# The first products of a feed-forward layer issued in the last slots of the softmax layer ahead of it

## The chip, the cores and the metric

The kernel is one launch on one NeuronCore of a Trainium2 chip. The metric is the device time in microseconds of one execution. The engines that the text speaks of are PE (TensorE: matrix products and transposes), ACT (ScalarE), DVE (VectorE) and POOL (GpSimd); each works through a queue of its own in order, and they wait for one another by semaphores.

## The reference

Twelve layers on a tensor of 4 batches x 256 tokens x 512 features in fp32: four kinds of attention, each with a feed-forward layer of its own kind before and behind it. In short:

```python
x = x + 0.5 * L0_ffn(ln(x));  x = x + L0_attn(ln(x));  x = x + 0.5 * L0_ffn(ln(x))
x = x + 0.5 * L1_ffn(ln(x));  x = x + L1_attn(ln(x));  x = x + 0.5 * L1_ffn(ln(x))
x = x + 0.5 * L2_ffn(ln(x));  x = x + L2_attn(ln(x));  x = x + 0.5 * L2_ffn(ln(x))
x = x + 0.5 * L3_ffn(ln(x));  x = x + L3_attn(ln(x));  x = x + 0.5 * L3_ffn(ln(x))
# L0_ffn: h = 2*relu(s0 * x @ (+-1));  h = 2*relu(s1 * h' @ (+-1));  s2 * h' @ (+-1)
# L2_ffn: x @ W.T + bias + (a low-rank product for some batches);  L3_ffn: x @ (W*scale).T
# L0_attn (causal, 8 key heads), L2_attn (not causal), L3_attn (causal): softmax attention, 32 heads of 16
# L1_attn: a chunked state-space form with decays, not softmax
```

`ln` is a layer norm over the features without weights.

## The kernel before

The whole `x` stays in SBUF. The layers are numbered 0 to 11 and named in `LAYERS`: `l0f l0a l0f l1f l1a l1f l2f l2a l2f l3f l3a l3e`. Each layer goes through the 4 batches b in order. Operands are split into a high and a low part (fp32r), so that a product of 512 features is 12 matmuls of 128x512 for one half (128 tokens) of a batch: 4 blocks of features times 3 combinations of parts. The order on each engine is the order in which the code is written for it; nothing reorders it.

**The softmax layers** (1 `l0a`, 7 `l2a`, 10 `l3a`) are a software pipeline over slots from -6 to 77; one batch has 16 slots. In slot s (0 to 63) PE issues the first score products (`first`, into PSUM banks 2 and 3, of which DVE takes the maxima, line 1366), in slot s+6 the second score products (`second`, lines 1870 and 1873, into banks 0 and 1, of which ACT takes the exponentials, line 1019), and every second slot the products with the values (`values`, line 1908, 16 small matmuls, into bank 6). In the causal layers masks are written into banks 0 and 1 ahead of `second` (line 1890). Around these stand works on banks 4, 5 and 7 (`extras`): projections, transposes, and the output products. The next exponentials of a bank can't start before the last are read, so PE and ACT alternate. Slots 64 to 69 are the last that have exponentials; they have no first scores. In slot 64 PE transposes the last maxima (line 1812), in slot 67 and behind slot 70 blocks of the context (line 1818; in `l0a`, slot 66 has four transposes of a weight of another layer too, line 1805), then the context itself (line 1829), and in slots 76 and 77 it issues the output products of the last batch (line 1673, 26 matmuls with bias, 24 without). DVE adds them to `x` (line 1475). In slots 52 and 53 the input of the next layer's batch 0 has been normed, transposed and split into `xT(0)`.

**The feed-forward layers behind them** (2 `l0f`, 8 `l2f`, 11 `l3e`). PE first waits for the last residual of the softmax layer (`res`). The norm of batch 1 is a chain that starts at that point too: DVE moments (lines 1253 to 1260), POOL a Newton root (lines 784 to 791), ACT `centre` and `scaled` (lines 949, 958), PE transposes (`norm_T`, line 1689), ACT and DVE split them (lines 939 and 1229). In all three `norm_T` stands between products of batch 0 on PE:

```python
for t in range(TT):                       # ffn, on PE
    E.need("xT", t - 1)
    terms = rows(u, t, w, 0, DIM, bias)
    if kind == "l2f":
        if t == 0:
            norm_T(l, b)                  # waits for the norm of batch b + 1
            E.need("tm", 1)
        terms += [...]                    # 3 low-rank terms
    E.sig(product(PS[:, 2 * u + t, :], terms), "out")
    if t == 0 and kind != "l2f" and has_norm(l, b):
        norm_T(l, b)
```

In `l2f` a low-rank product (`lt`, 12 matmuls of 128x256, banks 4 and 5) stands ahead of `norm_T`. In `l0f`, `hidden(b, 0)` is 32 matmuls of 128x256 and stands ahead of `norm_T`; ACT evicts it by lines 977 and 978, in its queue behind `scaled`.

Of the kernel before, what the change touches and what calls it, by code (L numbers as in the profile page):

```python
# [17 lines left out]
ACT = mybir.ActivationFunctionType  # L18
# [3 lines left out]
P = 128  # L22
BATCH, SEQ, DIM = 4, 256, 512
KT = DIM // P
TT = SEQ // P
HEADS, HD = 32, 16
# [10 lines left out]
LAYERS = ["l0f", "l0a", "l0f", "l1f", "l1a", "l1f", "l2f", "l2a", "l2f", "l3f", "l3a", "l3e"]  # L37
# [78 lines left out]

FIRST_SLOT, LAG, LAST_SLOT = -6, 6, 78
CLOADS = 160
WEIGHT_SLOTS = {18: 0, 32: 1, 49: 2, 66: 3}


# [43 lines left out]
def work_bank(c, *w):  # L165

    return (4, 5, 7)[c["nth"][w] % 3]


def out_slot(b):  # L170
# [61 lines left out]
def build(nc, dram, out, chains):  # L232
    ctx = ExitStack()
    with ctx:
# [158 lines left out]
        scl = col(4)  # L393
# [18 lines left out]
        def xT(slot, s):  # L412
            return xT01[:, slot, s] if slot < 2 else xT23[:, slot - 2, s]
# [517 lines left out]
        def _(act):  # L931
# [36 lines left out]
            def l0f(l):  # L968

                def hidden(b, m):  # L970
                    full, raw_, hi = (("h1", "h1r", "h1h"), ("h2", "h2r", "h2h"))[m]
                    E.to(l, b)
                    for j in range(2):
                        E.need(full, j + 1)
                        raw = hraw[:, m, j * 512:(j + 1) * 512]
                        E.need(("h1l", "h2l")[m], j - 1)
                        E.sig(act.activation(raw, PS[:, 2 * m + j, :], ACT.Relu, scale=scl[:, m:m + 1]), raw_)
                        E.sig(act.activation(hid[:, m, 0, 2 * j:2 * j + 2, :].rearrange("p k t -> p (k t)"), PS[:, 2 * m + j, :], ACT.Relu,
                                             scale=scl[:, m:m + 1]), hi)

                first_norm(l)
                for b in range(BATCH):
                    if has_norm(l, b):
                        scaled(l, b)
                    hidden(b, 0)
                    E.to(l, b)
                    ln_hi((b + 1) % 2)
                    next_norm(l, b)
                    hidden(b, 1)
# [211 lines left out]
        def _(dve):  # L1201
# [31 lines left out]
            def add_res(b, banks, factor):  # L1233
                for t in range(TT):
                    E.need("out", t + 1)
                    xs = x[:, xt(b, t), :]
                    if factor is None:
                        ins = dve.tensor_tensor(xs, PS[:, banks[t], :], xs, ALU.add)  # L1238
                    else:
                        ins = dve.scalar_tensor_tensor(xs, PS[:, banks[t], :], factor, xs, ALU.mult, ALU.add)  # L1240
                    E.sig(ins, "res")
# [59 lines left out]
            def ffn(l):  # L1301
                first_norm(l)
                for b in range(BATCH):
                    if LAYERS[l] == "l2f":
                        E.to(l, b)
                        E.need("lr", 1)
                        E.need("lh", 1)
                        E.sig(dve.tensor_tensor(lin[1], lraw, f32(lin[0]), ALU.subtract), "tm")
                    next_norm(l, b)
                    if (l, b) == (3, BATCH - 1):  # L1310
                        moments(l + 1, 1)
                    E.to(l, b)
                    if has_norm(l, b):
                        ln_lo((b + 1) % 2)
                    add_res(b, (2 * (b % 2), 2 * (b % 2) + 1), 0.5)

            def signs(m):

# [340 lines left out]
        def _(pe):  # L1659
# [7 lines left out]
                        ins = pe.transpose(PS[:, 6 + t, k * P:(k + 1) * P], xn[:, t, k * P:(k + 1) * P], ident)  # L1667
                    E.sig(ins, "lnT")

            def product(dst, terms, last=True):  # L1670

                for i, (a, b_) in enumerate(terms):
                    ins = pe.matmul(dst, a, b_, start=(i == 0), stop=(i == len(terms) - 1), skip_group_check=True)  # L1673
                return ins

            def rows(slot, t, w, c0, n, bias=None, ks=KT):

                r = [(xT(slot, a)[:, k, t * P:(t + 1) * P], w[b_][:, k, c0:c0 + n])
                     for k in range(ks) for a, b_ in ((0, 0), (1, 0), (0, 1))]
                return r + ([(ones65[0:65, :], bias[0:65, :])] if bias is not None else [])  # L1680
# [11 lines left out]
            def l0f(l):  # L1692

                def hidden(b, m):
                    if l == 0 and b == 0:
                        pe.wait_ge(S["wdq"], m + 1)
                    E.to(l, b)
                    for ft in range(KT):
                        src = (lambda k, s: xT(b % 2, s)[:, k, :]) if m == 0 else (lambda k, s: hid[:, 0, s, k, :])
                        ins = product(PS[:, 2 * m + ft // 2, (ft % 2) * SEQ:(ft % 2 + 1) * SEQ],  # L1700
                                      [(w0f[m][:, k, ft * P:(ft + 1) * P], src(k, s)) for k in range(KT) for s in range(2)])
                        if ft % 2:
                            E.sig(ins, ("h1", "h2")[m])

                def output(b):
                    E.to(l, b)
                    if l == 0 and b == 0:
                        pe.wait_ge(S["wdq"], 3)
                    E.need("h2l", 2)
                    E.need("res", 0)  # L1710
                    for t in range(TT):
                        E.sig(product(PS[:, 4 + t, :], [(hid[:, 1, s, k, t * P:(t + 1) * P], w0f[2][:, k, :])
                                                        for k in range(KT) for s in range(2)]), "out")

                for b in range(BATCH):
                    E.to(l, b)
                    E.need("xT", 0)
                    if b == 0:
                        E.need("res", 0)
                    hidden(b, 0)  # L1720
                    norm_T(l, b)
                    if b:
                        output(b - 1)
                    E.to(l, b)
                    E.need("h1l", 2)
                    hidden(b, 1)
                output(BATCH - 1)

            def ffn(l):
                kind = LAYERS[l]  # L1730
                w = {"l1f": w1f, "l2f": w2f, "l3f": w3f, "l3e": w3f}[kind]
                bias = {"l1f": bias_l1f, "l2f": bias_l2f, "l3f": None, "l3e": None}[kind]
                for b in range(BATCH):
                    u = b % 2
                    E.to(l, b)
                    E.need("res", 0 if b == 0 and LAYERS[l - 1] not in FFN else -2)
                    if kind == "l2f":
                        E.need("xT", 0)
                        E.sig(product(PS[:, 4 + u, 0:SEQ], [(wla[a][:, k, :], xT(u, s)[:, k, :])
                                                            for k in range(KT) for a, s in ((0, 0), (1, 0), (0, 1))]), "lt")  # L1740
                    for t in range(TT):
                        E.to(l, b)
                        E.need("xT", t - 1)
                        terms = rows(u, t, w, 0, DIM, bias)
                        if kind == "l2f":
                            if t == 0:
                                norm_T(l, b)
                                E.to(l, b)
                                E.need("tm", 1)
                            terms += [(lin[a][:, t * P:(t + 1) * P], wlb[b_][:, 0, :]) for a, b_ in ((0, 0), (1, 0), (0, 1))]  # L1750
                        E.sig(product(PS[:, 2 * u + t, :], terms), "out")
                        if t == 0 and kind != "l2f" and has_norm(l, b):
                            norm_T(l, b)

            def softmax(l):
# [158 lines left out]
                for slot in range(FIRST_SLOT, LAST_SLOT):  # L1914
                    if slot % 2 == 0 and 8 <= slot <= 70:
                        values((slot - 8) // 2)
                    if c["causal"]:
                        masked(slot)
                    if LAG <= slot < LAG + 64:
                        second(slot - LAG)  # L1920
                    if 0 <= slot < 64:
                        first(slot)
                    for what, b, k in extras(c, slot):
                        if what == "p":
                            project(b, k)
                        elif what == "c":
                            stacked(b, k)
                        elif what == "r":
                            outputs(b, k)
                        else:  # L1930
                            turned(what, b, k)

            def l1a(l):
                pe.wait_ge(S["winS"], 1)
# [223 lines left out]
```

## Time and profile before

| | |
|---|---|
| runs, us | 2106.23, 2111.92, 2111.93 (median 2111.92) |
| profiled execution, us | 2104.62, its span 2102.9 |
| PE | 1932.1 us busy, 92% of the span |
| DVE, ACT, POOL | 1275.8 (61%), 1038.9 (49%), 724.0 (34%) us busy |
| mean granted clock of PE | 0.937 of full speed |

Busy is the time in which an engine had an instruction under way; a wait is told beside the instruction that it delays. The granted clock is given as a share of the full 2.4 GHz; it has two levels, 1.00 and 0.50 (1.2 GHz), and a number between is a mean over a stretch.

### The profile page before, as it was taken

Reading aid. Unit: us, or ns where it says so; the run is one execution under the profiler, and the core shown is the slowest. Engines: PE = TensorE matmul, PEld = TensorE weight load, DVE = VectorE, ACT = ScalarE, POOL = GpSimd, SP = SyncE. Lnnn points to the kernel's source line nnn. Section 1 sums busy time; section 2 is a strip of 40 time slices with the busy share of each in tenths; the row PEclk is TensorE's granted clock in tenths of the full one; section 3 lists DMA queues with packets and bytes.
Section 4 is the critical chain, followed back from the end, with each engine's and each line's share of the span. In section 5 each row is a group of like instructions: output and inputs, shape, how many; then the busy total and the mean of one; then the engine's idle time right before and its main releaser. Section 6 shows DMA issues by size and latency. Waiting matters only on the chain.

```text
span 2102.9 us, 37537 instructions
## 1 busy us (share of the span) xinstructions
PE 1932.1 (92%) x14840; PEld 1540.0 (73%) x14840; DVE 1275.8 (61%) x2554; ACT 1038.9 (49%) x1848; POOL 724.0 (34%) x1033
## 2 busy tenths in 40 slices
PE   5789998899999999999999999878999979899997
PEld 5666665777888888788878887666777747777765
DVE  6665673555566666666666665454656624776753
ACT  3424443554556555665665655543455534254542
POOL 6899990750232322222222225265000325100001
PEclk8967898988999999999999999989999969899998
DMA  3000000201112111212121212011000101000001
GB/s 113 27 2 2 2 3 2 77 8 36 41 58 54 61 41 51 61 51 61 51 61 51 61 51 56 16 52 60 1 2 2 41 28 44 1 3 2 2 2 41
DMA packets 45677, 72.47 MB, mean 34 GB/s; under 512 B 4768, under 2 KB 14112, under 8 KB 45504
## 3 DMA queue, kind: packets, MB, share of 16 engines
q1 hardware_dynamic: 35248, 52.05, 8.0%
q10 hardware_dynamic: 9776, 17.44, 3.2%
q8 instruction: 119, 1.95, 0.4%
q0 software_dynamic: 480, 0.60, 0.1%
q14 instruction: 54, 0.44, 0.1%
HBM read 67.44 MB, written 2.23 MB: 33 GB/s over the span
## 4 chain that ended last, share of the span: by engine, by line
PE 81%; DVE 6%; POOL 4%; issue 4%; ACT 3%; DMA 2%; POOLq 0%; SPq 0%; ACTq 0%; DVEq 0%
PE PS L1673 50%; PE PS L1908 4%; PE PS L2029 4%; PE PS L1796 4%; PE PS L1870 3%; PE PS L1852 3%; PE PS L1964 3%; PE PS L1890 2%; PE PS L1689 1%; PE PS L2040 1%; DVE small L1366 1%; PE PS L2041 1%; PE PS L2043 1%; PE PS L1818 1%; ACT fa L1019 1%
## 5 line engine op out<-in xcount | busy, mean ns | idle before, releaser
L1673 PE MATMUL PS<-wC,xT 128*128 128x256 f32 (+2 forms) x1776 | 305.2, 327 | 13.3 <-POOL bias_attn L759 6.9
L1019 ACT ACTIVATE fa<-PS 128x384 f32<-128x384 f32 (+1 forms) x384 | 181.6, 526 | 231.4 <-PE PS L1873 230.1
L1673 PEld LDWEIGHTS PS<-wC,xT 128*128 128x128 f32 x1776 | 260.6, 200 | 39.2 <-issue 15.9
L1366 DVE TENSOR_REDUCE small<-PS 128x3 f32<-128x384 f32 (+1 forms) x384 | 213.3, 598 | 79.9 <-PE PS L1852 78.0
L659 POOL CAST wC<-stage 128x512 fp32r<-128x512 f32 x97 | 63.1, 651 | 402.3 <-PE PS L1673 231.0
L1673 PE MATMUL PS<-wC 128*128 128x512 f32 x768 | 190.9, 405 | 10.1 <-POOL wC L862 10.1
L862 POOL TENSOR_TENSOR wC<-fa,wC 128x512 fp32r<-128x512 f32 x64 | 85.3, 1353 | 302.8 <-ACT wC L1137 302.7
L1673 PEld LDWEIGHTS PS<-wC 128*128 128x128 f32 x768 | 145.4, 191 | 57.5 <-issue 20.8
L1673 PE MATMUL PS<-xT,wC 128*128 128x256 f32 x1152 | 150.6, 290 | 2.2 <-issue 2.2
L1673 PEld LDWEIGHTS PS<-xT,wC 128*128 128x128 f32 x1152 | 142.7, 193 | 9.6 <-issue 9.6
L1673 PE MATMUL PS<-rt,wC 128*128 128x256 f32 x1152 | 149.7, 288 | 0.0
L1673 PEld LDWEIGHTS PS<-rt,wC 128*128 128x128 f32 x1152 | 141.5, 192 | 7.8 <-issue 7.8
L784 POOL TENSOR_SCALAR small<-small 128x2 f32<-128x2 f32 x34 | 7.6, 225 | 382.9 <-DVE small L1260 342.5
L660 POOL TENSOR_TENSOR wC<-stage,wC 128x512 fp32r<-128x512 f32 x97 | 127.1, 1310 | 7.9
L1673 PE MATMUL PS<-xT,wA 128*128 128x256 f32 x928 | 126.2, 293 | 3.1 <-DVE x L1475 1.7
L1673 PEld LDWEIGHTS PS<-xT,wA 128*128 128x128 f32 x928 | 117.3, 194 | 12.3 <-issue 8.8
L823 POOL TENSOR_SCALAR dq<-dq,small 128x512 f32<-128x512 f32 x60 | 122.7, 2044 | 6.1
L1602 DVE SCALAR_TENSOR_TENSOR fa<-PS,small,fa 128x128 f32<-128x128 f32 x384 | 102.2, 343 | 31.6 <-PE PS L2029 28.7
L1796 PE MATMUL PS<-ident,fa 128*128 128x128 f32 x704 | 109.7, 305 | 12.4 <-DVE fa L1421 12.4
L1673 PE MATMUL PS<-rt,wA 128*128 128x256 f32 x832 | 115.3, 297 | 5.9 <-DVE rt L1278 5.9
L1673 PEld LDWEIGHTS PS<-rt,wA 128*128 128x128 f32 x832 | 107.1, 198 | 15.2 <-issue 7.7
L1238 DVE TENSOR_TENSOR x<-PS,x 128x512 f32<-128x512 f32 x64 | 44.2, 691 | 107.6 <-PE PS L1673 107.6
(266 smaller groups left out, 3884.6 us busy)
## 6 DMA issues: line engine op xcount, KB each, us to landing
fa<-scratch_G ACTq DMA_DIRECT2D x66, 256.0 KB, 4.3
stage<-in_w_l1a_q SPq DMA_DIRECT2D x32, 256.0 KB, 3.2
stage<-in_w_l1a_g SPq DMA_DIRECT2D x32, 256.0 KB, 2.9
stage<-in_w_l1a_o SPq DMA_DIRECT2D x32, 256.0 KB, 2.9
stage<-in_w_l1a_kv SPq DMA_DIRECT2D x17, 256.0 KB, 3.1
stage<-in_w_l2a SPq DMA_DIRECT2D x12, 256.0 KB, 2.7
stage<-in_w_l3a SPq DMA_DIRECT2D x12, 256.0 KB, 2.7
x<-in_x SPq DMA_DIRECT2D x4, 512.0 KB, 9.6
```

Source lines behind the costliest of these rows:

```text
L659: E.link(e.tensor_copy(hi, staged(slot, ch)))
L660: e.tensor_tensor(lo, staged(slot, ch), f32(hi), ALU.subtract).then_inc(wprep[slot], 1)
L823: E.link(pool.tensor_scalar(dqtmp, idx[:, ot, :], float(c), lut[:, ot, c:c + 1], ALU.is_equal, ALU.mult))
L862: E.sig(pool.tensor_tensor(fcol(1, c), lrs[:, c * 512:(c + 1) * 512], f32(fcol(0, c)), ALU.subtract), "fl")
L1019: E.sig(act.activation(V.pt[:, 2 * (i % 2) + j, 0:cols], PS[:, j, 0:cols], ACT.Exp, scale=c["scale"]), "pt")
L1366: E.sig(dve.tensor_reduce(nm[:, o_ % 2, 0:n, h:h + 1].rearrange("p t h -> p (t h)"), PS[:, 2 + j, 0:384 if c["causal"] else 512].rearrange ...
L1602: ins = dve.scalar_tensor_tensor(lM[:, j * 512 + at:j * 512 + at + P], PS[:, bank, at:at + P], w, d, ALU.mult, ALU.mult)
L1673: ins = pe.matmul(dst, a, b_, start=(i == 0), stop=(i == len(terms) - 1), skip_group_check=True)
L1796: ins = pe.transpose(PS[:, bank, n * P:(n + 1) * P], stack[:, t, 2 * pair:2 * pair + 2, :].rearrange("p h c -> p (h c)"), ident)
L1852: ins = pe.matmul(PS[:, 2 + j, at:at + nk], V.qT[64 * j:64 * j + 48, o_, pr, t * P:(t + 1) * P], V.kT[64 * j:64 * j + 48, o_, kp, 0:nk], s ...
L1908: ins = pe.matmul(PS[VWIN * j:VWIN * (j + 1), 6, at + q0:at + SEQ], V.vflat[b % 2][:, w0:w0 + VWIN], V.pt[:, j, kt * SEQ:kt * SEQ + SEQ - ...
L2029: E.sig(pe.matmul(PS[:, bank, :].rearrange("p (h i) -> p h i", h=GH), lk[:, kt * P:(kt + 1) * P], q4[:, :, qt * P:(qt + 1) * P], start=Tru ...
```

## The change

A new function on PE, `begin_next`, is called at the end of each of slots 64 to 69 of the three softmax layers. Ahead of `l0f` it issues all 32 matmuls of `hidden(0, 0)`, 6 in each of five slots and 2 in the last, and signals them; PE's own code for `hidden(0, 0)` in layer 2 goes. Ahead of `l2f` and `l3e` it issues the first 11 of the 12 products of each half of batch 0, 4 in each of five slots and 2 in the last, and leaves the group open; the feed-forward layer adds what is left (one product, the bias and the low-rank terms in `l2f`, one product in `l3e`). They go into banks 2 and 3, which are idle from slot 64 on. `pair_of` swaps the two pairs of banks in layers 2, 8, 9 and 11, so that batch 0 stands in banks 2 and 3 there. The first added matmul waits for the last maxima and for `xT(0)`. No instruction of ACT, DVE or POOL is added or moved, and no DMA.

```diff
+BEGUN = 3 * KT - 1
+def pair_of(l, b):
+    return (b + (l in (2, 8, 9, 11))) % 2
...
-                    add_res(b, (2 * (b % 2), 2 * (b % 2) + 1), 0.5)
+                    add_res(b, (2 * pair_of(l, b), 2 * pair_of(l, b) + 1), 0.5)
...
-                    hidden(b, 0)
+                    if b or not l:
+                        hidden(b, 0)
...
+            def begin_next(l, n):
+
+                E.to(l, BATCH - 1)
+                if n == 0:
+                    E.need("s1e", HEADS)
+                    E.need("xT", 2)
+                if LAYERS[l + 1] == "l0f":
+                    E.to(l + 1, 0)
+                    for i in range(6 * n, min(6 * n + 6, 2 * KT * KT)):
+                        ft, k, s = i // (2 * KT), i // 2 % KT, i % 2
+                        ins = pe.matmul(PS[:, 2 + ft // 2, (ft % 2) * SEQ:(ft % 2 + 1) * SEQ], w0f[0][:, k, ft * P:(ft + 1) * P],
+                                        xT(0, s)[:, k, :], start=(k, s) == (0, 0), stop=(k, s) == (KT - 1, 1), skip_group_check=True)
+                        if i % (4 * KT) == 4 * KT - 1:
+                            E.sig(ins, "h1")
+                    return
+                for i in range(4 * n, min(4 * n + 4, 2 * BEGUN)):
+                    t, j = divmod(i, BEGUN)
+                    a, b_ = rows(0, t, weights_of[LAYERS[l + 1]], 0, DIM)[j]
+                    pe.matmul(PS[:, 2 + t, :], a, b_, start=(j == 0), stop=False, skip_group_check=True)
...
-                        terms = rows(u, t, w, 0, DIM, bias)
+                        begun = b == 0 and LAYERS[l - 1] in SOFTMAX
+                        terms = rows(u, t, w, 0, DIM, bias)[BEGUN if begun else 0:]
...
-                        E.sig(product(PS[:, 2 * u + t, :], terms), "out")
+                        E.sig(product(PS[:, 2 * pair_of(l, b) + t, :], terms, begun), "out")
...
+                    if 64 <= slot < 70:
+                        begin_next(l, slot - 64)
```

Line numbers of PE's code are higher by 8 (products, `norm_T`) or 32 (softmax) in the changed kernel. The first place is PE in slots 66 to 68 of `l2a`: the values with the names `fa`, the second scores with `rt,wB`, and the transposes with `ident,fa`. Before:

```order
L1908 MATMUL PS<-fa 32x256 x8
L1870 MATMUL PS<-rt,wB 128x256 x2
L1873 MATMUL PS<-rt,wB 128x256 x2
L1870 MATMUL PS<-rt,wB 128x256 x2
L1873 MATMUL PS<-rt,wB 128x256 x2
L1818 MATMUL PS<-ident,fa 128x128 x4
L1908 MATMUL PS<-fa 32x256 x8
L1870 MATMUL PS<-rt,wB 128x256 x2
L1873 MATMUL PS<-rt,wB 128x256 x2
```

The same place of the changed kernel:

```order
L1940 MATMUL PS<-fa 32x256 x8
L1902 MATMUL PS<-rt,wB 128x256 x2
L1905 MATMUL PS<-rt,wB 128x256 x2
L1758 MATMUL PS<-wA,xT 128x512 x4
L1902 MATMUL PS<-rt,wB 128x256 x2
L1905 MATMUL PS<-rt,wB 128x256 x2
L1850 MATMUL PS<-ident,fa 128x128 x4
L1758 MATMUL PS<-wA,xT 128x512 x4
L1940 MATMUL PS<-fa 32x256 x8
L1902 MATMUL PS<-rt,wB 128x256 x2
L1905 MATMUL PS<-rt,wB 128x256 x2
L1758 MATMUL PS<-wA,xT 128x512 x4
```

Four added products (names `wA,xT`) stand at the end of each slot, ahead of the next slot's values or scores; in slot 67 they stand behind the transposes.

The second place is PE at the start of `l2f` (layer 8): `xT,wA` is the low-rank product, `ident,fa` is `norm_T`, `wA,rt` are the low-rank terms. Before:

```order
L1673 MATMUL PS<-xT,wA 128x256 x12
L1689 MATMUL PS<-ident,fa 128x128 x8
L1673 MATMUL PS<-wA,xT 128x512 x12
L1673 MATMUL PS<-bias_l2f,ones 128x512
L1673 MATMUL PS<-wA,rt 128x512 x3
L1673 MATMUL PS<-wA,xT 128x512 x12
L1673 MATMUL PS<-bias_l2f,ones 128x512
L1673 MATMUL PS<-wA,rt 128x512 x3
L1673 MATMUL PS<-xT,wA 128x256 x12
```

Changed:

```order
L1681 MATMUL PS<-xT,wA 128x256 x12
L1697 MATMUL PS<-ident,fa 128x128 x8
L1681 MATMUL PS<-wA,xT 128x512
L1681 MATMUL PS<-bias_l2f,ones 128x512
L1681 MATMUL PS<-wA,rt 128x512 x3
L1681 MATMUL PS<-wA,xT 128x512
L1681 MATMUL PS<-bias_l2f,ones 128x512
L1681 MATMUL PS<-wA,rt 128x512 x3
L1681 MATMUL PS<-xT,wA 128x256 x12
```

Each half of batch 0 has 1 product of 128x512 left where it had 12; `norm_T` stands where it stood.

The third place is PE at the start of `l3e` (layer 11), from the last output products of `l3a` (`wC,xT`) on. Before:

```order
L1673 MATMUL PS<-wC,xT 128x512 x24
L1673 MATMUL PS<-wB,xT 128x512 x12
L1689 MATMUL PS<-ident,fa 128x128 x8
L1673 MATMUL PS<-wB,xT 128x512 x24
L1689 MATMUL PS<-ident,fa 128x128 x8
```

Changed:

```order
L1681 MATMUL PS<-wC,xT 128x512 x24
L1681 MATMUL PS<-wB,xT 128x512
L1697 MATMUL PS<-ident,fa 128x128 x8
L1681 MATMUL PS<-wB,xT 128x512 x13
L1697 MATMUL PS<-ident,fa 128x128 x8
```

The 12 products ahead of `norm_T` are down to 1, and the 24 behind it (12 of batch 0, 12 of batch 1) to 13.

## Rows read from the trace of the kernel before

**Rows 1.** The page: busy time, and the chain that ended last.

```profile
PE 1932.1 (92%) x14840; PEld 1540.0 (73%) x14840; DVE 1275.8 (61%) x2554; ACT 1038.9 (49%) x1848; POOL 724.0 (34%) x1033
PE 81%; DVE 6%; POOL 4%; issue 4%; ACT 3%; DMA 2%; POOLq 0%; SPq 0%; ACTq 0%; DVEq 0%
```

**Rows 2.** Timeline of PE, `l2a`, slots 62 to 67: start, duration, instructions, [idle before].

```profile
1684.64 1.07 PE L1908 MATMUL PS<-fa 128*32 128x256 f32 x16
...
1687.32 0.39 PE L1870 MATMUL PS<-rt,wB 49*128 49x256 f32 x2 [0.93 <-ACT fa L1019]
...
1692.50 0.58 PE L1870 MATMUL PS<-rt,wB 49*128 49x256 f32 x2 [0.65 <-ACT fa L1019]
...
1694.47 1.94 PE L1908 MATMUL PS<-fa 128*32 128x256 f32 x16 [1.17 <-ACT fa L1019]
...
1699.03 1.11 PE L1818 MATMUL PS<-ident,fa 128*128 128x128 f32 x4
```

**Rows 3.** Timeline of PE, `l3a`, slots 66 to 68.

```profile
2043.38 0.86 PE L1908 MATMUL PS<-fa 128*32 128x256 f32 x16 [0.96 <-ACT fa L1019]
...
2048.05 1.51 PE L1908 MATMUL PS<-fa 128*32 128x256 f32 x16
```

**Rows 4.** Timeline of PE, `l0a`, slot 66.

```profile
343.61 1.08 PE L1805 MATMUL PS<-ident,dq 128*128 128x128 f32 x4
```

**Rows 5.** Stretches: length, busy us (instructions) of each engine, granted clock, DMA.

```profile
341.00:351.00 10.00, 7.39 (x100) 4.38 (x104) 1.28 (x3) 4.52 (x11) 0.00 (x0) 0.83 0.01 2
...
1680.00:1688.20 8.20, 7.26 (x57) 4.64 (x55) 3.96 (x6) 3.01 (x6) 7.00 (x8) 1.00 0.30 96
1688.20:1706.00 17.80, 12.32 (x86) 5.91 (x82) 2.56 (x6) 7.97 (x16) 0.29 (x1) 0.53 0.10 31
...
2039.30:2043.40 4.10, 2.48 (x46) 1.35 (x46) 1.26 (x4) 1.99 (x5) 0.00 (x0) 1.00 0.00 1
2043.40:2053.40 10.00, 7.19 (x84) 4.18 (x84) 0.68 (x2) 3.97 (x9) 0.00 (x0) 0.55 0.01 2
```

**Rows 6.** Timeline of PE, from the last output products of `l2a` into `l2f`.

```profile
1714.32 5.46 PE L1673 MATMUL PS<-wC,xT 128*128 128x512 f32 x12 [1.50 <-DVE xT L1462]
...
1723.99 1.69 PE L1673 MATMUL PS<-xT,wA 128*128 128x256 f32 x12 [0.78 <-DVE x L1475]
1730.29 1.91 PE L1689 MATMUL PS<-ident,fa 128*128 128x128 f32 x8 [4.61 <-issue]
1731.86 3.88 PE L1673 MATMUL PS<-wA,xT 128*128 128x512 f32 x12
...
1736.51 2.88 PE L1673 MATMUL PS<-wA,xT 128*128 128x512 f32 x12
...
1740.16 1.59 PE L1673 MATMUL PS<-xT,wA 128*128 128x256 f32 x12
```

**Rows 7.** Timelines in `l2f`: DVE's second half of batch 1's `xT`; POOL's next root.

```profile
1732.87 0.69 DVE L1229 TENSOR_TENSOR xT<-PS,xT 128x512 fp32r<-128x512 f32 x1 [0.16 <-ACT xT L939]
...
1736.55 0.19 POOL L791 TENSOR_TENSOR small<-small 128x2 f32<-128x2 f32 x1
```

**Rows 8.** Timeline at the start of `l3e`: PE, then DVE.

```profile
2069.43 3.04 PE L1673 MATMUL PS<-wB,xT 128*128 128x512 f32 x12 [0.78 <-DVE x L1475]
2075.57 1.97 PE L1689 MATMUL PS<-ident,fa 128*128 128x128 f32 x8 [3.10 <-ACT fa L958]
2077.19 6.35 PE L1673 MATMUL PS<-wB,xT 128*128 128x512 f32 x24
...
2077.35 0.69 DVE L1229 TENSOR_TENSOR xT<-PS,xT 128x512 fp32r<-128x512 f32 x1 [4.20 <-ACT xT L939]
```

**Rows 9.** Timeline at the start of `l0f` (layer 2): PE, then ACT.

```profile
366.53 4.06 PE L1673 MATMUL PS<-xT,wA 128*128 128x256 f32 x32 [0.88 <-DVE x L1475]
374.76 1.73 PE L1689 MATMUL PS<-ident,fa 128*128 128x128 f32 x8 [4.18 <-ACT fa L958]
...
375.23 0.67 ACT L977 ACTIVATE fa<-PS,small 128x512 f32<-128x512 f32 x1
```

More of the change, by code:

```diff
@@ L976, in hidden @@
                         E.need(("h1l", "h2l")[m], j - 1)
-                        E.sig(act.activation(raw, PS[:, 2 * m + j, :], ACT.Relu, scale=scl[:, m:m + 1]), raw_)
-                        E.sig(act.activation(hid[:, m, 0, 2 * j:2 * j + 2, :].rearrange("p k t -> p (k t)"), PS[:, 2 * m + j, :], ACT.Relu,
+                        bank = 2 * pair_of(l, m) + j
+                        E.sig(act.activation(raw, PS[:, bank, :], ACT.Relu, scale=scl[:, m:m + 1]), raw_)
+                        E.sig(act.activation(hid[:, m, 0, 2 * j:2 * j + 2, :].rearrange("p k t -> p (k t)"), PS[:, bank, :], ACT.Relu,
                                              scale=scl[:, m:m + 1]), hi)
@@ L1668, in ln_T, with product @@
                     E.sig(ins, "lnT")
-            def product(dst, terms, last=True):
+            def product(dst, terms, begun=False):
                 for i, (a, b_) in enumerate(terms):
-                    ins = pe.matmul(dst, a, b_, start=(i == 0), stop=(i == len(terms) - 1), skip_group_check=True)
+                    ins = pe.matmul(dst, a, b_, start=(i == 0 and not begun), stop=(i == len(terms) - 1), skip_group_check=True)
                 return ins
@@ L1699, in hidden @@
                         src = (lambda k, s: xT(b % 2, s)[:, k, :]) if m == 0 else (lambda k, s: hid[:, 0, s, k, :])
-                        ins = product(PS[:, 2 * m + ft // 2, (ft % 2) * SEQ:(ft % 2 + 1) * SEQ],
+                        ins = product(PS[:, 2 * pair_of(l, m) + ft // 2, (ft % 2) * SEQ:(ft % 2 + 1) * SEQ],
                                       [(w0f[m][:, k, ft * P:(ft + 1) * P], src(k, s)) for k in range(KT) for s in range(2)])
@@ L1727, in l0f @@
                 output(BATCH - 1)
+            weights_of = {"l1f": w1f, "l2f": w2f, "l3f": w3f, "l3e": w3f}
+            def begin_next(l, n):
[16 more added lines that the diff above has]
+                    pe.matmul(PS[:, 2 + t, :], a, b_, start=(j == 0), stop=False, skip_group_check=True)
             def ffn(l):
                 kind = LAYERS[l]
-                w = {"l1f": w1f, "l2f": w2f, "l3f": w3f, "l3e": w3f}[kind]
+                w = weights_of[kind]
                 bias = {"l1f": bias_l1f, "l2f": bias_l2f, "l3f": None, "l3e": None}[kind]
```

## The prediction, made before the changed kernel ran

> **What bounds the kernel now.** I read the page first, to see which engine the chain of waits runs through: PE is busy for 92% of the span and holds 81% of the chain [rows 1]. Taking 22 products off PE's busy places is therefore worth having, but the change takes no work off PE at all: it moves 32 matmuls of 128x256 and twice 22 of 128x512 to an earlier place. It pays only where PE now waits and will work instead, and where PE now works and somebody waits for it. So I read the timelines at three boundaries (layers 1 to 2, 7 to 8, 10 to 11), each at two places: the slots into which the products go, and the place that they leave. Then I read the granted clock of those stretches, since a moved matmul has two prices.
>
> In slots 64 to 69 PE and ACT alternate. PE issues the second scores, ACT takes their exponentials, and PE waits 0.96 us in the causal layers and 1.17 us in `l2a` [rows 2, 3] for each slot's exponentials. These are the holes. And they have a second effect: in `l2a` the clock is 1.00 up to 1688.2 us and a mean of 0.53 in the next 17.8; in `l3a` it is 1.00 up to 2043.4 and 0.55 in the 10 us that follow, and in `l0a` 0.83 over the same slots [rows 5]. At the low level the 16 products with the values take 1.94 us where they take 1.07 at the full one in `l2a`, and 1.51 against 0.86 in the causal layers; the first pair of a slot's second scores takes 0.58 against 0.39 [rows 2, 3].
>
> **Prices.** A 128x512 product: 2.88 / 12 = 0.24 us at full clock, 5.46 / 12 = 0.455 at half [rows 6]. A 128x256 product: 4.06 / 32 = 0.127 us at full clock [rows 9]; at half I take 256 columns by 1.2 GHz, 0.213. So a slot's addition is 4 x 0.24 = 0.96 us (half: 1.82), or 6 x 0.127 = 0.76 us (half: 1.28) ahead of `l0f`. From both sides, all of it costs between nothing (all in holes) and 44 x 0.24 + 32 x 0.127 = 14.6 us at full clock (none in holes). The rows with the holes decide, slot by slot.
>
> The Trainium skill ("TensorE: Matmul & The Clock Gate", section "Back-to-back issue gap") gives N / 2.4 + 2.5 ns, 216 ns for 512 columns. By it, an estimate, 22 products would be 4.75 us; by the row 5.3. I use the row, which has the weight loads in it.
>
> **The slots, layer by layer.** Slots 65, 66, 68 have a hole at least as wide as the addition at full clock, and slot 69 gets half of one: nothing. Slot 64 has the transposes of the maxima in its hole and 0.65 us left [rows 2]: +0.3 in the causal 512-column case, +0.1 ahead of `l0f`. In slot 67 four transposes (1.11 us at half clock, [rows 2], so some 0.65 at full) fill part of the hole, so about +0.5 (`l0f`: +0.3). In `l0a`, slot 66 has the other four transposes in its hole (1.08, [rows 4]): +0.4. So at full clock the slots get longer by 0.8 us in each causal layer.
>
> Against this stands the clock. The engine falls to 0.5 where its stretches are 60% busy (2.48 of 4.10 us ahead of the fall in `l3a`, [rows 5]) and is at 1.00 where it is nearly full (7.26 of 8.20). With the holes filled PE is some 90% busy in these slots. I take it that the clock stays up in `l0a` and `l3a`, and that in `l2a`, where it falls at about 1689, ahead of slot 64, it is back after the first slot or two.
> - `l3a`: the products with the values in slots 68 and 70 get back 0.65 each, four slots' masks and scores 0.35 each (0.19 for the first pair [rows 2], as much again for the second pair and the masks), a group of transposes 0.43: 3.1. Less 0.8 to 0.9: **-2.2 us**.
> - `l2a`: slot 64 at half clock costs 1.82 - 0.65 = +1.2, slot 67 +0.5. Back come three groups of values at 0.87 (slots 66, 68, 70), five slots' scores at 0.2, a group of transposes 0.43: 4.0. The output product (5.46 us for its first 12 where 2.88 is full speed, [rows 6]) begins in whatever state the quiet stretch ahead of it leaves; I give it -1. Together **-3.4 us**.
> - `l0a`: its clock was low for only a third of the stretch (mean 0.83), worth 1.0, and a group of transposes behind 0.4. Less 0.8: **-0.6 us**.
>
> **`l2f`.** PE: low-rank product, a wait of 4.61 us, `norm_T`, then 32 matmuls up to 1740.16, when batch 1 begins [rows 6]. Its input was there at 1732.87 + 0.69 = 1733.56 [rows 7], so batch 1 waited for PE alone. Now 10 matmuls are left. The 22 that go took 11/12 of 3.88 and of 2.88 us, 6.2; but the clock is at half when `norm_T` begins (1.91 us for 8), and the work that remains gets that half clock instead, so I count 22 at 0.24, less a little: **-4.9 us**. Batch 1's `norm_T` waits for `scaled` on ACT, which waits for this same low-rank product, so it comes forward as well; POOL has its root ready at 1736.74 [rows 7], and ACT asks for it once it has evicted the low-rank product, which now ends at about 1740.16 + 1.59 - 4.9 = 1736.9: just in time.
>
> **`l3e`.** The first 12 products lie in a wait: 3.04 us ahead of a hole of 3.10 [rows 8]. Taking them away gives nothing but a hole of 5.8. The second 12 lie between `norm_T` and batch 1. Batch 1's first half is there at 2077.35 + 0.69 = 2078.04, and PE reached it half way through the 24, at 2077.19 + 6.35 / 2 = 2080.4 or somewhat later, because the clock is low in the first part: up to 2.7 us. With a longer hole ahead the clock may stay down for longer; I take off 0.9. **-1.8 us.**
>
> **`l0f`.** 4.06 us of products, then a wait of 4.18 for the norm [rows 9]. And ACT's line 977, which reads them, stands in its queue behind `scaled` and starts at 375.23, 4.6 us behind the products' end [rows 9]. Both who could gain are late for the norm chain (moments, root, `centre`, `scaled`), which starts at the last residual and is not touched. **0 us**. The wait grows from 4.2 to 8.2 us, and `norm_T` may lose the 0.2 us that its first transposes had of the full clock (1.73 against 1.91 in `l2f`).
>
> The swapped banks cost nothing: the pairs still alternate from batch to batch, and from layer 8 to layer 9.
>
> **The sum.** -0.6 - 3.4 - 2.2 - 4.9 - 1.8 + 0 = -12.9 us. Against the profiled execution, 2104.6 to 2091.7. The runs shown lie higher (median 2111.9, which is 7.3 above it, lowest 2106.2), so I put the forecast between: 2111.9 - 12.9 = 2099.0, and one less because the median shown is at the upper edge of its own runs: **2098 us**. About 0.3% (6.3 us) is what a measurement of this kernel can tell from no change.
>
> **Rivals.**
> - *The clock doesn't come back in `l2a`.* For: it falls ahead of slot 64 there, and stays at 0.5 through stretches in which PE is 70% busy [rows 5]. Then slots 64 to 68 pay 1.2 + 3 x 0.65 + 1.7 = 4.8 instead of gaining 3.4: -12.9 + 8.2 = -4.7, 2107 us.
> - *The norm chain binds in `l2f` and `l3e`.* PE arrives early and waits for batch 1's next norm, as it already waits 4.61 and 3.10 us for the first [rows 6, 8]. Against: POOL's and ACT's parts of it are done before PE asks. The two terms would halve: -9.5, 2102 us.
> - *Slower: the clock stays at half in all three.* The Trainium skill says that matmuls start and end in program order ("TensorE: Matmul & The Clock Gate", section "The mechanism"), and the trace agrees, as far as each row of [rows 2] starts behind the one above it. As a mechanism of this kernel: each added product stands ahead of the next slot's scores, and what doesn't fit in the hole moves all that follows. At half clock 1.82 against 0.96 costs in `l3a` 1.2 + 3 x 0.86 + 1.8 = 5.6, in `l2a` 4.8, in `l0a` (1.28 a slot) 0.6 + 2 x 0.3 + 1.3 + 0.8 = 3.3. Sum +13.7, less 4.9 and 1 in the layers behind: +7.8, 2120 us. It decides from where fewer than about half of the slots run at full clock.
> - *Nothing that can be measured*: the holes fill, but the output product and the longer waits ahead of `norm_T` lose to the clock what the slots win; -4 or less.
>
> **Chances.** The sum's case 0.62; low clock in `l2a` 0.16; norm chain 0.10; nothing 0.06; slower 0.06. The first holds -8 to -19 and is faster; the second is on the border, more often the same; the third mostly faster. Faster 0.75, same 0.19, slower 0.06. The range: from 2086 (clock up everywhere, the output product at full speed in all three layers, 1.5 to 2.6 us each) to 2109 (the second rival on a slow set of runs); outside are the slower case and some of the last.
>
> **What would show it.** In slots 65 to 69 PE's idle goes from 0.96 and 1.17 us to under 0.3; the clock over slots 64 to 69 is above 0.9 in `l0a` and `l3a`, and above 0.75 in `l2a`. The values take 0.86 us in `l3a`'s slot 68. From `norm_T`'s start to batch 1's low-rank product in `l2f` is 5 us (9.9 before). In `l0f` the time from the last residual to ACT's line 977 is unchanged. In `l3e` batch 1's products start within 0.3 us of DVE's first half of `xT`. What would make it wrong: products with the values still at 1.5 or 1.9 us in these slots, idle at the slots' ends beside longer slots, or a new idle of PE in batch 1 of `l2f`.

## The result, and the profile after

The changed kernel took 2089.53 us (median of 4, 2088.91 to 2091.14) against 2111.93 for the kernel before (median of 4, 2106.23 to 2112.27): a ratio of 0.9901, 95% interval 0.9884 to 0.9919. Forecast were 2098 us, in a range of 2086 to 2109. Two more comparisons below gave 0.9938 (0.9917 to 0.9959) and 0.9926 (0.9912 to 0.9940), so the effect is nearer to -16 than to -21 us; what the first, larger ratio is worth is part of what follows.

The page of the changed kernel, busy times and chain, hardly differs from [rows 1]:

```profile
PE 1925.5 (92%) x14840; PEld 1536.6 (74%) x14840; DVE 1276.8 (61%) x2554; ACT 1038.2 (50%) x1848; POOL 725.9 (35%) x1033
PE 82%; DVE 6%; POOL 4%; issue 3%; ACT 3%; DMA 2%; POOLq 0%; SPq 0%; DVEq 0%; ACTq 0%
```

PE's timeline in slots 64 to 70 of `l2a` (L1940 values, L1902 second scores, L1758 added products, L1850 and L1861 transposes) answers [rows 2]:

```profile
1688.90 1.17 PE L1758 MATMUL PS<-wA,xT 128*128 128x512 f32 x4
1690.00 0.38 PE L1902 MATMUL PS<-rt,wB 49*128 49x256 f32 x2
...
1691.68 1.07 PE L1940 MATMUL PS<-fa 128*32 128x256 f32 x16
...
1694.93 0.63 PE L1850 MATMUL PS<-ident,fa 128*128 128x128 f32 x4
1695.32 1.17 PE L1758 MATMUL PS<-wA,xT 128*128 128x512 f32 x4
1696.42 1.07 PE L1940 MATMUL PS<-fa 128*32 128x256 f32 x16
...
1700.77 1.07 PE L1940 MATMUL PS<-fa 128*32 128x256 f32 x16 [0.51 <-ACT fa L1027]
1702.72 0.63 PE L1850 MATMUL PS<-ident,fa 128*128 128x128 f32 x4 [0.89 <-ACT fa L1034]
1704.26 1.06 PE L1861 MATMUL PS<-ident,fa 128*128 128x128 f32 x8 [0.90 <-DVE fa L1479]
1706.98 4.57 PE L1681 MATMUL PS<-wC,xT 128*128 128x512 f32 x12 [1.67 <-DVE xT L1470]
```

The holes of 1.17 us are gone (the rows of slots 65 to 69 show no idle), and the values take 1.07 us in place of 1.94: the clock is at its full level. Two transpose steps follow in the quiet stretch behind slot 70, the four and the eight ahead of the output products. In the kernel before, where the clock was low there, they are slower:

```profile
1708.89 1.09 PE L1818 MATMUL PS<-ident,fa 128*128 128x128 f32 x4 [0.89 <-ACT fa L1026]
1710.88 1.94 PE L1829 MATMUL PS<-ident,fa 128*128 128x128 f32 x8 [0.90 <-DVE fa L1471]
```

Stretches of the changed kernel, columns as in [rows 5]: first slots 64 to 69 of `l0a`, `l2a` and `l3a`, from the first added product to the values of slot 70; then the same three layers from about slot 64 (in `l0a` slot 66) to the last residual:

```profile
332.07:343.20 11.13, 10.57 (x134) 7.80 (x132) 1.29 (x3) 6.42 (x15) 0.00 (x0) 1.00 0.01 2
1688.90:1700.77 11.87, 11.13 (x81) 6.36 (x79) 0.69 (x2) 7.21 (x14) 0.00 (x0) 1.00 0.14 45
2030.90:2042.60 11.70, 11.41 (x122) 6.98 (x120) 0.68 (x2) 5.97 (x14) 0.00 (x0) 1.00 0.01 2
...
337.98:358.89 20.91, 17.01 (x112) 12.06 (x112) 4.04 (x8) 4.41 (x9) 0.00 (x0) 0.76 0.00 0
1688.26:1714.80 26.54, 22.31 (x142) 14.15 (x138) 3.78 (x9) 8.93 (x17) 0.00 (x0) 0.94 0.07 21
2030.81:2055.86 25.05, 21.26 (x176) 14.27 (x172) 3.35 (x7) 7.65 (x17) 0.00 (x0) 0.93 0.00 1
```

In this execution, what is low of the clock lies in the quiet stretch and the output products. The start of `l2f`, for [rows 6]:

```profile
1715.54 1.69 PE L1681 MATMUL PS<-xT,wA 128*128 128x256 f32 x12 [0.78 <-DVE x L1483]
1721.84 1.94 PE L1697 MATMUL PS<-ident,fa 128*128 128x128 f32 x8 [4.60 <-issue]
1723.43 0.78 PE L1681 MATMUL PS<-wA,xT 128*128 128x512 f32 x1
...
1727.78 1.59 PE L1681 MATMUL PS<-xT,wA 128*128 128x256 f32 x12
1730.95 1.23 PE L1697 MATMUL PS<-ident,fa 128*128 128x128 f32 x8 [1.58 <-issue]
```

From `norm_T` to batch 1's low-rank product are 5.9 us where [rows 6] have 9.9. At the start of `l3e`, for [rows 8], the wait has grown from 3.10 to 5.63 us, and the 12 products of batch 1 take 4.67:

```profile
2056.61 0.50 PE L1681 MATMUL PS<-wB,xT 128*128 128x512 f32 x1 [0.79 <-DVE x L1483]
2062.74 1.97 PE L1697 MATMUL PS<-ident,fa 128*128 128x128 f32 x8 [5.63 <-ACT fa L965]
2064.36 0.77 PE L1681 MATMUL PS<-wB,xT 128*128 128x512 f32 x1
2065.36 4.67 PE L1681 MATMUL PS<-wB,xT 128*128 128x512 f32 x12 [0.23 <-DVE xT L1237]
```

In `l0f` ACT reads the first products at

```profile
368.42 0.67 ACT L985 ACTIVATE fa<-PS,small 128x512 f32<-128x512 f32 x1
```

**How the boundaries are measured.** DVE's instructions are the same in both kernels, one for one, so the time between two of them can be compared in every run. "Slots" is the time from the second residual of batch 2 (slot 61) to the last residual of the layer (slot 77). For `l2a`, DVE's rows of the kernel before and of the changed one are

```profile
1684.75 0.69 DVE L1475 TENSOR_TENSOR x<-PS,x 128x512 f32<-128x512 f32 x1 [1.85 <-PE PS L1673]
1723.25 0.69 DVE L1475 TENSOR_TENSOR x<-PS,x 128x512 f32<-128x512 f32 x1 [2.29 <-PE PS L1673]
```

```profile
1683.08 0.69 DVE L1483 TENSOR_TENSOR x<-PS,x 128x512 f32<-128x512 f32 x1 [1.85 <-PE PS L1681]
1714.80 0.69 DVE L1483 TENSOR_TENSOR x<-PS,x 128x512 f32<-128x512 f32 x1 [2.28 <-PE PS L1681]
```

so 38.50 and 31.72 us. "`l2f`" is from there to batch 1's low-rank product on PE (1740.16 - 1723.25 in the kernel before), "`l3e`" from its last softmax residual to the last residual of the program. All runs, in us (the names are those of the experiments below; bold where the place has been changed):

| profile | `l0a` slots | `l2a` slots | `l2f` | `l3a` slots | `l3e` | ahead of `l0a` slot 61 | span |
|---|---|---|---|---|---|---|---|
| before | 33.05 | 38.50 | 16.92 | 33.88 | 30.29 | 332.64 | 2102.9 |
| null | 33.82 | 36.35 | 17.99 | 35.85 | 30.28 | 325.97 | 2103.6 |
| only_l2 | 35.58 | **31.72** | **12.90** | 33.92 | 30.37 | 325.55 | 2094.6 |
| changed | **32.87** | **31.71** | **12.98** | **30.91** | **29.63** | 326.02 | 2089.4 |
| again | **32.29** | **32.39** | **13.10** | **30.77** | **29.75** | 327.04 | 2088.6 |
| third | **31.53** | **33.10** | **12.83** | **30.69** | **28.32** | 330.56 | 2092.8 |
| copies | **31.54** | **32.39** | 16.67 | **30.99** | 30.26 | 331.00 | 2095.8 |
| fillers_only | **29.47** | **31.62** | 16.76 | **30.78** | 30.41 | 332.92 | 2094.0 |
| two_a_slot | **33.17** | **31.33** | **15.40** | **31.29** | **30.41** | 323.93 | 2091.0 |
| tail | **30.86** | **30.13** | **11.90** | **29.41** | **28.71** | 329.05 | 2082.0 |
| tail_l3e | **30.84** | **30.12** | **11.92** | **29.38** | **27.50** | 330.09 | 2082.4 |
| wait | **31.52** | **34.56** | **10.43** | **32.47** | **27.49** | 333.14 | 2098.6 |
| both | **29.48** | **31.67** | **10.44** | **30.89** | **27.48** | 326.68 | 2079.6 |

### The profile page after: what moved, and what is told of

Its sections match the earlier page's. It is cut to its first block, busy times and chain, and to the rows that moved or that the text cites. A ratio compares the mean times of both kernels' runs of the same rounds, so it can differ in the third digit from the quotient of the medians.

```text
span 2089.4 us, 37540 instructions
## 1 busy us (share of the span) xinstructions
PE 1925.5 (92%) x14840; PEld 1536.6 (74%) x14840; DVE 1276.8 (61%) x2554; ACT 1038.2 (50%) x1848; POOL 725.9 (35%) x1033
## 4 chain that ended last, share of the span: by engine, by line
PE 82%; DVE 6%; POOL 4%; issue 3%; ACT 3%; DMA 2%; POOLq 0%; SPq 0%; DVEq 0%; ACTq 0%
PE PS L1681 51%; PE PS L2063 4%; PE PS L1940 4%; PE PS L1828 4%; PE PS L1902 3%; PE PS L1884 3%; PE PS L1998 3%; PE PS L1922 2%; PE PS L1697 1%; PE PS L2074 1%; PE PS L2077 1%; PE PS L2075 1%; DVE small L1374 1%; PE PS L1850 1%; ACT fa L1027 1%
## 5 line engine op out<-in xcount | busy, mean ns | idle before, releaser
L1681 PEld LDWEIGHTS PS<-xT,wA 128*128 128x128 f32 x896 | 113.7, 195 | 11.2 <-issue 7.7
```

Source lines behind the costliest of these rows:

```text
L1681: ins = pe.matmul(dst, a, b_, start=(i == 0 and not begun), stop=(i == len(terms) - 1), skip_group_check=True)
```

## The experiments

**null: no edit.**

> The kernel before, with no edit, timed against itself and profiled a second time. It settles how far two executions drift apart where nothing differs, and how long each of the three boundaries takes in another execution. If the two profiles (2104.6 and 2091.1 us) are typical, this one's boundaries take the same as in the first profile of before within 1 us each, and its layers ahead of the first changed instruction differ by several us at random. Ratio 1.000 within 0.003.

Ratio 0.9987 (0.9968 to 1.0006), a median of 2106.4 us. Untouched boundaries vary by up to 2.5 us, and the first 330 us, which are the same instructions in every kernel here, by 9 (323.93 to 333.14). The 30 executions of the kernel before in this comparison lie from 2099.5 to 2119.4 us. "Within 1 us" was too narrow, and any single pair of profiles can mislead by several us: before and null are the same kernel, and their first parts differ by 6.7.

**again: the changed kernel once more.**

> The changed kernel once more, in the same company. Theory A (clock and moved work both pay) has last slots plus output products shorter than in before by 0 to 3 us in l0a, 3 to 7 in l2a and 3 in l3a, and 4 and 0.7 us less in l2f and l3e, sum -15; the remaining 6 us of the measured -21 are then drift. Theory B (the whole -21 is made by the change) has a sum of the boundaries of about -20 in this profile. Ratio 0.990.

Ratio 0.9938 (0.9917 to 0.9959), -13 us. The boundaries add up as theory A has it: against the means of the untouched ones, `l0a` 32.29 - 34.15 = -1.9, `l2a` 32.39 - 37.43 = -5.0, `l3a` 30.77 - 34.55 = -3.8, `l2f` 13.10 - 17.09 = -4.0, `l3e` 29.75 - 30.32 = -0.6: -15.3. Theory B is out.

**copies: holes filled, no work moved.** To the kernel before is added

```diff
+                    if 64 <= slot < 70:
+                        copies_next(l, slot - 64)      # the products of begin_next, results unused
```

> The order of before, and besides it copies of the same 32 and twice 22 products in slots 64 to 69, into the idle banks 2 and 3, whose results nobody reads; the feed-forward layers do all their products as before. It has the filled holes without the moved work. Theory A: the clock stays up in these slots, so 7 to 10 us faster than before (ratio 0.996), all of it between slot 64 and the last residual. Rival C (the clock has no part in it, only moved work pays): the copies cost what does not fit into the holes, 0.8 us in each layer, so 2 us slower (ratio 1.001).

Ratio 0.9963 (0.9946 to 0.9980): 76 matmuls more, and 8 us less. In `l2a` PE's rows are those of the changed kernel:

```profile
1690.12 1.17 PE L1745 MATMUL PS<-wA,xT 128*128 128x512 f32 x4
...
1697.64 1.07 PE L1926 MATMUL PS<-fa 128*32 128x256 f32 x16
```

and the stretch around them is at the full clock:

```profile
1690.00:1702.00 12.00, 11.27 (x84) 6.47 (x82) 0.68 (x2) 7.24 (x14) 0.00 (x0) 1.00 0.15 46
```

`l2f` (16.67) and `l3e` (30.26) are as before. The three boundaries sum to -2.6 - 5.0 - 3.6 = -11.2 us, as much as the same three places give in the changed kernel (-1.9 - 5.0 - 3.8 = -10.7, mean of its three profiles). Rival C, that only moved work pays, is refuted. What the moved work adds is in `l2f` and `l3e`.

**only_l2: one boundary.** `begin_next` is called in layer 7 alone, and the banks are swapped in layers 8 and 9 alone.

> The change at one boundary alone: l2f's first products in l2a's last slots, pairs of banks swapped in layers 8 and 9; the others as in before. Theory A: half of the effect or more, -8 to -11 us (ratio 0.9955): 4 to 7 in the slots and the output product, 4 in l2f. Rival C: -4 us (0.998).

Ratio 0.9952 (0.9934 to 0.9970), -10 us; in the profile -5.7 in the slots and -4.2 in `l2f`, against the untouched means. The other places are as without the change, though `l0a`, 35.58, is the slowest of the three untouched ones.

**tail: the holes behind the last exponentials filled too.**

```diff
+                    if slot in (70, 71, 74):
+                        spare_products(l + 1, {70: 3, 71: 3, 74: 5}[slot] * (2 if LAYERS[l + 1] == "l0f" else 1))
```

> The changed kernel, and besides it products whose results nobody reads in the holes behind the last exponentials: 3 of 128x512 in slot 70, 3 in slot 71, 5 in slot 74 (twice as many of 128x256 ahead of l0f), into bank 0. It asks what the clock costs in the quiet stretch and in the output products. If that cost is real, the output products of the last batch (24 to 26 matmuls, 7.2 to 9.3 us in the changed kernel) take 6.2 at full clock, and each boundary's last slots get 1 to 2 us shorter, 3 to 5 us in all (ratio 0.998 against the changed kernel). The rival is that a filler that doesn't quite fit delays the transposes: 0.5 us longer at each boundary and no gain.

Ratio 0.9881 (0.9863 to 0.9898), 2087.43 us. The output products of `l2a` in this kernel start with

```profile
1705.62 2.98 PE L1681 MATMUL PS<-wC,xT 128*128 128x512 f32 x12 [0.52 <-DVE xT L1470]
```

against 5.46 in [rows 6] and 4.57 in the changed kernel. All three boundaries get 1.4 to 2.3 us shorter than the mean of the three profiles of the changed kernel, and `l2f` by 1.1. That is 6.6 us in all, where 3 to 5 were expected. For `l3a` part of it is not the fillers' doing: in again and third the output products of `l3a` ran at full clock without them (24 in 5.72 and 5.71 us; 7.21 in the first profile of the changed kernel, 5.70 here), and what tail doesn't have there is a fall of the clock ahead of slot 64, which both of them had.

**wait: the waits ahead of `norm_T` filled.** 60, 16 and 20 spare products in `l0f`, `l2f`, `l3e`.

```diff
+                            if begun:
+                                spare_products(l, 20)      # l3e; 16 in l2f, 60 of 128x256 in l0f
                             norm_T(l, b)
```

> The changed kernel, and besides it products whose results nobody reads in PE's wait ahead of the first norm_T: 60 of 128x256 in l0f, 16 of 128x512 in l2f, 20 in l3e, into bank 0. The prediction's terms for l2f (-4.9) and l3e (-1.8) came out as -4.1 and -0.6. If the missing part is the half clock that the longer wait leaves behind, norm_T and the products behind it run at the full clock here: l2f 1 to 2 us shorter than in the changed kernel, l3e 2 us shorter, l0f 1 to 2. If instead something else binds there (the norm chain of the next batch), nothing gets shorter. -4 us in all against 0 or slightly more.

`l3e` takes 27.49 us, 2.1 less than in the first profile of the changed kernel: the half clock behind the wait was the missing part there. `l2f` reaches batch 1 2.5 us sooner (10.43), but its lead is used up afterwards, as the next run shows. Ratio 0.9924 (0.9900 to 0.9947); in this profile the clock was low in slot 64 of `l2a` and again in its output products (5.46 us for the first 12), 34.56 us for the slots, and the boundaries sum to only about 1 us less than in the changed kernel. In `l0f` the forecast 1 to 2 us did not come: `norm_T` takes 1.27 us in place of 1.94, but ACT reads the first products 9.54 us behind the last residual (9.53 to 9.56 in all runs), and the first residual of `l0f` comes 29.59 us behind it, 29.59 to 29.74 in the changed kernel.

**both.**

> The two sets of spare products together. If the clock is what both fill, their gains add: 7 to 9 us below the changed kernel, ratio 0.990 to the kernel before. If either delays a step, its loss is here too.

Ratio 0.9889 (0.9872 to 0.9906), 2088.52 us; no better than the tail alone. The boundaries sum to 7.7 us less than in the changed kernel, as was expected; those of `l2a` and `l3a` (31.67 and 30.89) are 1.5 longer than in tail with the same products, because the clock fell ahead of slot 64 (16 products with the values take 1.57 us there, 1.07 in tail). In `l2f` there is a new wait. PE's second `norm_T`, ACT's `scaled` that it waits for, and POOL's root that this waits for:

```profile
1722.14 1.94 PE L1697 MATMUL PS<-ident,fa 128*128 128x128 f32 x8 [2.59 <-issue]
...
1721.32 1.33 ACT L965 ACTIVATE fa<-fa,small 128x512 f32<-128x512 f32 x2 [0.89 <-POOL small L798]
...
1721.09 0.20 POOL L798 TENSOR_TENSOR small<-small 128x2 f32<-128x2 f32 x1
```

The wait is 2.59 us where it was 1.58, and at its end the clock is low (1.94 us for 8 transposes). POOL comes to this root after two pieces of `l3f`'s weights, 3.95 us from 1713.67 on, though DVE's moments for it are there at 1715.09. This is the rival of the norm chain, and it decides once PE is 2.5 us earlier than the change alone makes it: the next low-rank product comes 13.7 us behind this one, 11.6 in tail and in the changed kernel.

**two_a_slot: half as much moved.** 6 of 12 products of each half, 2 a slot (`BEGUN = 6`).

> The changed kernel with 6 of 12 products of each half moved in place of 11, 2 a slot ahead of l2f and l3e (l0f as in the changed kernel). Moved work alone would give 6/11: l2f -2.3 of -4.1 us. In the slots it asks how full the holes must be: if 2 products a slot (0.48 us of a hole of about 1) hold the clock up, l2a and l3a keep their whole gain in the slots (-5.4 and -3.7 us, and 0.5 more since nothing overflows); if not, they take about as long as before.

Ratio 0.9923 (0.9907 to 0.9938). The slots of `l2a` keep their whole gain and those of `l3a` all but half a microsecond (31.33 and 31.29 us; 32.40 and 30.79 in the changed kernel), though PE still waits half a microsecond in most slots:

```profile
1691.79 0.39 PE L1902 MATMUL PS<-rt,wB 49*128 49x256 f32 x2 [0.51 <-ACT fa L1027]
...
1693.46 1.07 PE L1940 MATMUL PS<-fa 128*32 128x256 f32 x16
```

`l2f` keeps 1.7 of its 4.1 us, where 6/11 would be 2.2, and `l3e` nothing (30.41).

**tail_l3e: the tail's fillers and `l3e`'s.**

> The changed kernel with spare products in slots 70, 71 and 74, and 20 of 128x512 in PE's wait in l3e alone; none in the waits of l0f and l2f, where the two runs that had them got at most half a microsecond. By the pieces seen so far: the three boundaries 30.2, 30.4 and 29.4 us as with the tail's products alone, l3e 31.3 in place of 33.5, so a profile some 7 us below the changed kernel's and a ratio of 0.987 to the kernel before. If instead the low ratio with the tail's products alone (0.988) was the luck of its executions, it comes back at 0.990 or above.

2087.62 us, ratio 0.9888 (0.9871 to 0.9904): each piece came out as forecast or within 0.6 us (30.84, 30.12, 29.38; `l3e` is 31.3 in place of 33.5 in the expectation because it counts to the end of the span there, and came out as 31.4, or 27.50 in the measure of the table), but the whole equals that of the tail alone within the intervals. In `l3e`:

```profile
2057.95 1.27 PE L1697 MATMUL PS<-ident,fa 128*128 128x128 f32 x8 [1.06 <-ACT fa L965]
...
2060.11 2.99 PE L1681 MATMUL PS<-wB,xT 128*128 128x512 f32 x12 [0.66 <-DVE xT L1237]
```

Tail, both and tail_l3e are below the changed kernel by some 7 us (6.6, 7.7 and 7.9 by the boundaries, against the mean of its three profiles) and can't be told from one another.

**fillers_only: nothing moved, both fillers.** copies and the spare products of tail, in the kernel before.

> The order and all products of the kernel before, and besides them only products whose results nobody reads: copies in slots 64 to 69 and the spare products in slots 70, 71 and 74. No product is moved, so what it gains is the clock alone. From the boundaries with both fillers (30.5, 30.5, 29.4 us against 33.4, 37.4, 34.5 in before): -15 us, ratio 0.993. If the copies' effect of about -10 already has all there is, 0.996.

Ratio 0.9918 (0.9906 to 0.9931), 2094.66 us, with every product of the kernel before still in its place. In the same comparison the changed kernel has 0.9926. So the gain is as large as that of the change, from the clock alone. It takes fillers in more places than the change has, though: those of copies alone brought half. The boundaries sum to -4.7 - 5.8 - 3.8 - 0.3 = -14.6 us, where -15 was expected.

**third.**

> The changed kernel a third time. Its ratio was 0.990 (0.988 to 0.992) first and 0.994 (0.992 to 0.996) then, while the boundaries summed to -15 us both times. If the sum of the boundaries is the effect, this one is 0.993 within 0.002; if the first ratio was, 0.990.

Ratio 0.9926 (0.9912 to 0.9940), -15.6 us: the sum of the boundaries is the effect, -15.4, -15.3 and -17.1 in the three profiles, and the first ratio was most likely a favourable draw of executions; no run shows more of its cause. In this profile the clock does fall ahead of slot 64 of `l2a`, and is back with the second scores of slot 65:

```profile
1688.19 1.62 PE L1940 MATMUL PS<-fa 128*32 128x256 f32 x16
...
1690.71 1.76 PE L1758 MATMUL PS<-wA,xT 128*128 128x512 f32 x4
1692.40 0.39 PE L1902 MATMUL PS<-rt,wB 49*128 49x256 f32 x2
...
1692.83 1.20 PE L1758 MATMUL PS<-wA,xT 128*128 128x512 f32 x4
```

## Why the prediction was right, and where it was not

The direction, the two mechanisms and the places were as forecast; the sizes of the terms were not, and their errors have both signs, so that the sum is in proportion nearer than most of its parts; that is luck. The terms, against the mean of the three profiles of the changed kernel minus that of the untouched ones:

| term | forecast | measured |
|---|---|---|
| `l0a` slots | -0.6 | -1.9 |
| `l2a` slots | -3.4 | -5.0 |
| `l3a` slots | -2.2 | -3.8 |
| `l2f` | -4.9 | -4.1 |
| `l3e` | -1.8 | -1.1 |
| `l0f` | 0 | 0 |
| sum | -12.9 | -15.9 |

- *Prices.* Four added products take 1.1 to 1.25 us from row to row, somewhat more than the 0.96 of the forecast, and still just fill the hole: from the second scores of slot 66 to those of slot 67 in `l2a` are 1.67 us, and null has 1.68 from slot 64 to slot 65, at full clock and with no added product. The Trainium skill ("TensorE: Matmul & The Clock Gate", section "Back-to-back issue gap") has 216 ns for 512 columns, as the gap of an isolated matmul. The trace is above it: 0.24 us in [rows 6], and 2.98 / 12 = 0.25 for the output products at full clock in tail.
- *The slots* were under-sized in all three layers. That the added products keep the clock up was right, and copies shows that it is the products' presence and not their usefulness. What the sum has too small in `l2a` and `l3a` is the transposes. It counts one group of four, 0.43 us; slot 67 has such a group, and in the quiet stretch behind slot 70 stand another four and then eight. From the four transposes behind slot 70 to the first output product are 5.43 us in both profiles of before, in both layers, and 4.25 to 4.37 in the three of the changed kernel. That is 1.1 to 1.2 us in each layer, where 1.6 are missing.
- *The fall ahead of slot 64* in `l2a`, with the clock back after a slot or two, came in third (1.62 us for the values, 1.76 for slot 64's added products, full speed from slot 65 on) and not in the two other profiles of the changed kernel, where the values take 1.07 us up to slot 70 (in the first the clock is granted 1.00 from 1684.0 to 1701.5). In `l3a` it is the other way round: again and third have it, the first doesn't. The trace of before on which the forecast rests shows one placing of the fall; in null it falls in slot 65 of `l2a`. For `l0a` too that trace was the best of three (33.05, 33.82, 35.58): measured from it the change brings -0.8, close to the forecast -0.6.
- *The output product* was given 1 us in `l2a` and nothing elsewhere. From its first matmul to the last residual of `l2a` are 8.93 and 7.90 us in the two profiles of before, 7.82, 8.38 and 7.68 in the three of the changed kernel, and 6.23 in tail: the quiet stretch mostly leaves it the half clock. In `l3a` they are 7.40 and 7.33 before, and 7.25, 5.76 and 5.74 changed: a gain of 1.1 on average that the sum doesn't have.
- *`l2f`* was over-sized by 0.8. The ten products left run at half clock (0.78 for the first, in the rows above), as the text said, but "a little less" than 22 at 0.24 was too little to take off: from `norm_T` to batch 1 are 5.9 us where 5 were forecast. In the run both, where all of this is at full clock, they are 3.4 us; the run tail gets back 1.1 us.
- *`l3e`* is in proportion the most over-sized term: "with a longer hole ahead the clock may stay down for longer; I take off 0.9" from 2.7. The first twelve products of batch 1 took 4.67 us where 2.99 is full speed, so the clock took 1.7, and 0.6 to 0.7 was left of the gain in two of the three profiles. In third they took less of the half clock and `l3e` 28.32, so it varies; with the wait filled it is 27.5, or -2.8, which is the 2.7 of the forecast without the clock. Batch 1's products start at 2065.36, 0.15 us behind DVE's first half (2064.52 + 0.69), as forecast.
- *`l0f`* as forecast: from the last residual to ACT's eviction 375.23 - 365.69 = 9.54 us before, 368.42 - 358.89 = 9.53 after. The wait ahead of `norm_T` is 9.3 us where 8.2 was forecast, and `norm_T` 1.94. Its 32 products are worth something only as filler in `l0a`'s slots.
- *The rival "clock stays low"* was seen nowhere as a whole; its nearest case is wait's `l2a`, 34.56 us, where slot 64 and the output products were low and the slots between were not. *The rival of the norm chain* is real, but begins 2.5 us beyond the change.
- *The base.* The profiled execution of before, 2104.6 us, and the median shown, 2111.9, are both ordinary draws from 2099 to 2119. I moved the forecast by 1 us for that, where the uncertainty was several. The reason given for the lower end of the range, 2086, reaches only to about 2091 (2098 less 2.6 in each layer, and the 1 us counted already in `l2a`). That the first median, 2089.5, lies inside is partly luck: it rests on 5 us of the range for which no term was given.

What stays open: why the clock falls ahead of slot 64 in one execution and not in another, and why the first 330 us of the same instructions take 324 to 333 us. The granted clock there differs from run to run (from 150 to 210 us: 0.74 in before, 0.80 in null, which is the same kernel, 0.80 in the changed one, 0.77 in wait), but no experiment changed anything in that part.

## What to carry to other kernels

Where PE waits a microsecond at every step of a pipeline, look at the granted clock of the stretch first: filling the same waits with dense products was worth half of the change here or more even where their results were of no use (-8 of -16 us by the ratios, -11.2 of -15.9 by the boundaries), and moving the work gave the rest. Take the waits of the tail along, since what matters is the clock in which the critical products behind a quiet stretch start. And judge a change of under one per cent by the time between instructions that both kernels share, over several profiles, since executions of the same instructions differed by up to 9 us in their first 330.

## What the runs showed of the hardware

Holes filled half way were enough here: 2 products in each slot, with 0.51 us of waiting left, held the clock of `l2a` at its full level as well as 4 did. And 120 matmuls of pure filler (fillers_only) brought 17 us, so most of their own time must lie in waits. The transposes run at either level too: the eight ahead of the output products take 1.94 us in the low stretch of the kernel before and 1.06 in `l2a` of the changed one. The Trainium skill ("TensorE: Matmul & The Clock Gate", section "Loop structure matters more than you think") states that the loop nest decides whether matmuls stay at the fast clock. The trace agrees: the same 16 products with the values take 1.94 us with waits of 1.17 us around them, and 1.07 us with the waits filled.
